# Another timetable for expert pairs, gathers and sums, and split weights kept at chunk turns

## The chip, the cores and the metric

The kernel runs on one core of a Trainium2 chip. Its metric is the device time in microseconds; the figure is the median of several runs. Engines are named as in the profile: PE (matmul), PEld (weight load of PE), DVE, ACT, POOL and SP, which only issues DMA.

## What is computed

One transformer layer on x of 2 x 1024 tokens of 512: modulated layer norm, attention with 16 heads, residual, a second modulated layer norm, and a mixture of experts with 32 experts of width 352, four per token, 64 slots each, beside a shared expert of width 1408. The change touches the second half alone:

```python
probs = jax.nn.softmax(x @ Wr, axis=-1)
topw, topi = jax.lax.top_k(probs, K)
topw = topw / jnp.sum(topw, axis=-1, keepdims=True)
shared = silu(x @ Wsg) * (x @ Wsu) @ Wsd
shared = shared * jax.nn.sigmoid(x @ Wse)
...
g = silu(jnp.einsum('ech,ehf->ecf', xe, Wg))
u = jnp.einsum('ech,ehf->ecf', xe, Wu)
ye = jnp.einsum('ecf,efh->ech', g * u, Wd)
y_pair = ye[sel, posc] * (w * valid)[:, None]
out = shared.at[tok].add(y_pair)
```

The layer's result is x + gb * that sum.

## The kernel before

Everything here is in `finish`. The 2048 tokens are 16 tiles of 128 (TT) and four chunks (CH) of 512. The shared expert's width is 11 columns of 128 (FT). The shared loop has NS = 44 steps: step n is column j = n % 11 of chunk c = n // 11. To keep 32-bit precision with fp32r operands, each column's weights (gate, up and down, 128 x 1536, 768 KB) are split in a high part `w_h` (ACT, L1659) and a low part `w_l` (DVE, L1864); both have three slots, used as n % 3, and the raw weights `w_raw` have two. Every product is three matmuls (high x high, low x high, high x low). PE does in step n: gate of n (L1531, 12 matmuls), up of n (12), down of n-1 (L1545, 12, into four accumulators). ACT makes sil from gate and gu_h from gu, DVE makes gu = sil * up (L1996) and gu_l (L2000).

Between these stand three points per step, g = 3n, 3n+1 and 3n+2, on every engine: at a point each engine does whatever is placed there by hand. DVE does in step n: point 3n, the split for step n+1, gu, point 3n+1, gu_l, point 3n+2. ACT: the split for n+1, sil, point 3n, gu_h, points 3n+1 and 3n+2. What is placed at points:

- up to point 35 the projection, norm and routing of the second half of the tokens; DVE's route_first gives the mask (L1820) that PE's position matmuls (L1511) need; POOL scatters rows of the tokens to the experts' slots (L1430);
- the 16 expert pairs, each with four stages at four points in a row from STARTS[e]: stage 0 transposes the pair's tokens (L1557), 1 gate and up (L1566), 2 transposes the hidden rows (L1572), 3 down (L1580). SP loads the tokens of e+1 at stage 0 (L1283), gate and up weights of e+2 at stage 1 (L1287, 2816 KB), down weights of e+1 at stage 3 (L1291 and L1292, 1024 and 384 KB, one buffer), and stores the rows of e at stage 3 (L1296);
- after the last pair POOL clears two buffers and gathers each token tile's four rows from the experts' results (L1451, four per tile, buffers for four tiles);
- combine, 16 tiles in two halves each, at the points HALF_AT: the first half has ACT's weighted first row (L1665) and two DVE operations (L1871), the second one more of these, a product with gb (L1883) and for tiles 0 to 11 the sum with `rest` (L1887), which SP loads back from DRAM (L1300) and whose result it stores (L1377); tiles 12 to 15 are summed into `res` (L1890);
- at point 33c + 2 DVE's add_shared for the chunk just done: eight operations (L1901, L1905) that free the accumulators for the next chunk's down.

SP works in order too. Behind point 33c + 2, at the start of step 11c + 1, it stores the chunk's four residual tiles (L1305), and then, when the stores have landed, loads the next four (L1313). The first two rest loads are issued in step 34 behind these.

STARTS was 40 to 94 with gaps of three or four points, and HALF_AT 102 to 131:

```python
STARTS = [40 + (54 * e) // 15 for e in range(E // 2)]
HALF_AT = [LAST + 3 + (30 * h) // (2 * TT) for h in range(2 * TT)]
```

Of the kernel before, what the change touches and what calls it, by code (L numbers as in the profile page):

```python
# [29 lines left out]
P = 128  # L30
# [17 lines left out]
def ge(eng, sem, value):  # L48

    if isinstance(value, int) and value <= 0:  # L50
        return
    eng.wait_ge(sem, value)
# [1038 lines left out]
def finish(nc, x, mod_rows, ctx_t, wsh, wgu, wd_a, wd_b, x1_d, res_d, xe_d, ye_d, ident, late, ready, out):  # L1091
# [9 lines left out]
    TAIL = 34  # L1101
    STARTS = [40 + (54 * e) // 15 for e in range(E // 2)]
    GOT = 4
# [3 lines left out]
    ROWS = H2_ROWS  # L1107
    HALF_AT = [LAST + 3 + (30 * h) // (2 * TT) for h in range(2 * TT)]
    assert STARTS[-1] + 3 < LAST

    def pairs_at(g, t):
# [16 lines left out]
    with ExitStack() as ctx:  # L1128
# [115 lines left out]
        def rows(t, n=1):  # L1244
            return slice(t * P, (t + n) * P)
# [14 lines left out]
        def _(eng):  # L1260
# [15 lines left out]

            def load_shared(n):
                ge(eng, s_ws, n - 1)
                eng.dma_start(w_raw[:, n % 2], wsh[n % FT]).then_inc(s_wl[n % 2], 16)

# [17 lines left out]
            def load_rest(t):  # L1298
                ge(eng, s_tot, t - 1)
                eng.dma_start(rest[t % 2], res_d[rows(t), :]).then_inc(s_rest[t % 2], 16)  # L1300

# [28 lines left out]
            def point(g):  # L1330
# [24 lines left out]
                for n in pairs_at(g, 3):  # L1355
                    if n == PR - 1:
                        eng.wait_ge(s_py, TT)
                        load_gu(0)
                if g == TAIL + 4:
                    wait_routed(eng)  # L1360
                    load_x(0)
                    load_down(0)
                    load_gu(1)
# [17 lines left out]
            for n in range(NS):  # L1381
                if n + 2 < NS:
                    load_shared(n + 2)
                if n % FT == 1 and n > FT:
                    store_res(n // FT - 1)
                    load_res(n // FT)
                if n == NS - FT + 1:
                    eng.wait_ge(s_e1, E // 2 - 1)
                    for t in range(2):
                        load_rest(t)  # L1390
                for part in range(PTS):
                    point(PTS * n + part)
# [64 lines left out]
        def _(eng):  # L1457
# [59 lines left out]
            def gate_up(n, part):  # L1517
                bank, done, used = ((ps_g, s_g, s_sil), (ps_u, s_u, s_gu))[part]
                c, j = n // FT, n % FT
                eng.wait_ge(s_ws, n + 1)  # L1520
                if j == 0 and c == 0:
# [6 lines left out]
                for k in range(KT):  # L1528
                    col = part * D + k * P
                    for m, (w, h) in enumerate(((w_h, h2h), (w_l, h2h), (w_h, h2l))):  # L1530
                        mm = eng.matmul(bank[:], w[:, n % 3, col:col + P], h[:, k, c * HALF:(c + 1) * HALF],  # L1531
                                        start=(k == 0 and m == 0), stop=(k == KT - 1 and m == 2))
                mm.then_inc(done, 1)

            def down(n):
# [7 lines left out]
                for q in range(QC):  # L1543
                    for m, (g, w) in enumerate(((gu_h, w_h), (gu_h, w_l), (gu_l, w_h))):
                        mm = eng.matmul(acc[q][:], g[:, n % 2, q * P:(q + 1) * P], w[:, n % 3, 2 * D:3 * D],  # L1545
                                        start=(j == 0 and m == 0), stop=(j == FT - 1 and m == 2))
# [79 lines left out]
        def _(eng):  # L1626
# [29 lines left out]
            def split(n):  # L1656
                eng.wait_ge(s_wl[n % 2], 16 * (n // 2 + 1))
                ge(eng, s_dn, n - 2)
                eng.activation(w_h[:, n % 3], w_raw[:, n % 2], ACT.Copy).then_inc(s_wh, 1)  # L1659

# [70 lines left out]
        def _(eng):  # L1731
# [130 lines left out]
            def split(n):  # L1862
                eng.wait_ge(s_wh, n + 1)
                eng.tensor_tensor(w_l[:, n % 3], w_raw[:, n % 2], w_h[:, n % 3].bitcast(F32),  # L1864
                                  ALU.subtract).then_inc(s_ws, 1)
# [187 lines left out]
```

## Time and profile before

| what | us |
|---|---|
| median of 3 runs | 1328.24 |
| lowest and highest | 1326.18, 1328.42 |
| the profiled execution's own time | 1326.75 |
| its span, first to last instruction | 1325.0 |
| busy in it: PE, DVE, ACT, POOL | 1232.1 (93%), 772.0 (58%), 546.0 (41%), 532.7 (40%) |

The span is the profile's; 1.75 us lie around it. The mean granted clock of the execution was 0.959. The attention half takes until some 640 us; the shared loop runs from 714.1 to 1316.4 us. In the rows further down, "busy" is the union of an engine's instructions; a row of a timeline is start, duration, engine, line, operation, output and inputs, shapes, count, and in brackets the idle time before it and what ended it.

### The profile page before, as it was taken

The numbers are of one execution on the slowest core, as the hardware profiler recorded it, in microseconds if no ns is written. First come the engines' busy times: TensorE is split into PE (matmuls) and PEld (weight loads), VectorE is DVE, ScalarE is ACT, GpSimd is POOL, SyncE is SP. The second block draws the span as 40 slices with busy tenths as digits, with TensorE's granted clock in tenths as the row PEclk, the third lists the DMA queues.
The fourth block names the chain that finished last, engine by engine and source line by source line (L and its number), as shares of the span: only waits on it lengthen the run. The fifth ranks groups of instructions, "written<-read, shape, count | busy, mean of one in ns | idle before, by whom it ended". The sixth has DMA issues, their size and how long they took to land. (4 is left out here: it accounts for less than half of the span.)

```text
span 1325.0 us, 17369 instructions
## 1 busy us (share of the span) xinstructions
PE 1232.1 (93%) x6120; PEld 763.5 (58%) x6120; DVE 772.0 (58%) x1376; ACT 546.0 (41%) x925; POOL 532.7 (40%) x341
## 2 busy tenths in 40 slices
PE   4988999999999999999848999979999999995986
PEld 2774555555555555554227888866666565664774
DVE  6527666666666666667856877762222422324897
ACT  2520555555555555556614545432222222221432
POOL 2131466666666666557710353550000000025771
PEclk7995999999999999999977999999999999998998
DMA  7613223333332332223034583539878798827550
GB/s 259 225 47 82 57 66 73 74 73 73 73 73 66 74 73 65 65 66 119 18 103 136 197 265 115 175 128 387 321 298 322 274 378 331 330 111 260 173 172 32
DMA packets 79470, 206.40 MB, mean 156 GB/s; under 512 B 22902, under 2 KB 31734, under 8 KB 74520
## 3 DMA queue, kind: packets, MB, share of 16 engines
q1 hardware_dynamic: 68760, 195.80, 44.8%
q0 software_dynamic: 10624, 9.50, 2.5%
q8 instruction: 49, 0.80, 0.2%
q14 instruction: 37, 0.30, 0.1%
HBM read 163.71 MB, written 41.16 MB: 155 GB/s over the span
## 5 line engine op out<-in xcount | busy, mean ns | idle before, releaser
L767 POOL TENSOR_TENSOR acc<-probs 128x1024 f32<-128x1024 f32 x126 | 301.0, 2409 | 188.5 <-PE ps_o L861 185.4
L976 DVE TENSOR_REDUCE mx<-ps_s 128x1 f32<-128x512 f32 x512 | 317.3, 684 | 88.9 <-PE ps_s L813 87.5
L951 ACT ACTIVATE probs<-ps_t 128x512 f32<-128x512 f32 x512 | 271.1, 599 | 145.9 <-PE ps_t L831 126.2
L813 PE MATMUL ps_s<-stack 96*128 96x512 f32 x512 | 220.3, 453 | 5.6 <-issue 4.0
L831 PE MATMUL ps_t<-stack 98*128 98x512 f32 x512 | 206.5, 414 | 3.1 <-ACT probs L951 3.1
L813 PEld LDWEIGHTS ps_s<-stack 96*128 96x128 f32 x512 | 98.0, 196 | 102.6 <-DVE mx L976 62.4
L831 PEld LDWEIGHTS ps_t<-stack 98*128 98x128 f32 x512 | 96.3, 190 | 69.8 <-ACT probs L951 41.3
L842 PE MATMUL ps_o<-probs,v_all 128*32 128x512 f32 x1024 | 136.4, 605 | 0.0
L1443 POOL MEMSET e_gu<- 128x4096 f32 x1 | 3.5, 3522 | 274.2 <-PE ps_b L1566 274.2
L1726 ACT ACTIVATE gu_h<-gu 128x512 fp32r<-128x512 f32 x44 | 27.8, 632 | 171.9 <-DVE gu L1996 171.9
L1430 POOL DMA_INDIRECT xe_d<-h,slot_i x64 | 73.4, 1147 | 58.9 <-DVE slot_i L1860 41.8
L1864 DVE TENSOR_TENSOR ws_l<-ws_raw,ws_h 128x1536 fp32r<-128x1536 f32 x44 | 77.1, 1752 | 32.4 <-ACT ws_h L1659 32.4
L1531 PE MATMUL ps_gate<-h2h,ws_h 128*128 128x512 f32 x176 | 74.5, 423 | 21.9 <-DVE ws_l L1864 19.7
L1911 DVE TENSOR_TENSOR e_h<-e_sil,ps_b 128x352 f32<-128x352 f32 x16 | 8.3, 521 | 139.7 <-ACT e_sil L1677 139.7
L1451 POOL DMA_INDIRECT e_gu<-ye_d,slots x64 | 74.3, 1161 | 37.5 <-issue 19.5
L1545 PE MATMUL ps_acc<-ws_h,gu_h 128*128 128x512 f32 x176 | 73.2, 416 | 4.9 <-DVE gu_l L2000 2.7
L1659 ACT ACTIVATE ws_h<-ws_raw 128x1536 fp32r<-128x1536 f32 x44 | 65.3, 1484 | 24.7 <-PE ps_acc L1545 13.4
L967 DVE TENSOR_TENSOR part<-ps_s,part 128x512 fp32r<-128x512 f32 x32 | 22.0, 692 | 89.3 <-ACT part L924 89.3
L1531 PE MATMUL ps_up<-h2h,ws_h 128*128 128x512 f32 x176 | 71.4, 406 | 0.0
L1531 PE MATMUL ps_gate<-h2h,ws_l 128*128 128x512 f32 x176 | 71.0, 404 | 0.0
L1531 PE MATMUL ps_gate<-h2l,ws_h 128*128 128x512 f32 x176 | 71.0, 403 | 0.0
L1545 PE MATMUL ps_acc<-ws_l,gu_h 128*128 128x512 f32 x176 | 70.7, 402 | 0.0
(240 smaller groups left out, 2053.5 us busy)
## 6 DMA issues: line engine op xcount, KB each, us to landing
e_gu<-in_wgu SPq DMA_DIRECT2D x16, 2816.0 KB, 10.3
ws_raw<-in_wsh SPq DMA_DIRECT2D x44, 768.0 KB
stack<-part SPq DMA_DIRECT2D x184, 128.0 KB, 2.3
e_da<-in_wd_a SPq DMA_DIRECT2D x16, 1024.0 KB, 6.0
e_db<-in_wd_b SPq DMA_DIRECT2D x16, 384.0 KB, 7.5
x_sb<-in_x SPq DMA_DIRECT2D x16, 256.0 KB, 4.2
wm<-in_wmod SPq DMA_DIRECT2D x4, 1024.0 KB, 7.2
xe_d<-zero SPq DMA_DIRECT2D x16, 256.0 KB, 9.0
```

Of the source, the lines that this page charges most:

```text
L767: eng.tensor_tensor(acc[:, hd, :], old, new, ALU.add).then_inc(s_add[hd], 1)
L813: eng.matmul(bank(what), stack[0:STACK, u % SLOTS3, hd, qt * P:(qt + 1) * P], stack[0:STACK, u % SLOTS3, 2 + hd, cc * HALF:(cc + 1) * HALF ...
L831: eng.matmul(ps_t[tile % BANKS][:], stack[:, u % SLOTS3, 2 + hd, kt * P:(kt + 1) * P], stack[:, u % SLOTS3, hd, cc * HALF:(cc + 1) * HALF] ...
L842: mm = eng.matmul(ps_o[HN * g:HN * (g + 1), 0, :], v_all[:, QT * (u // NI) + kt, head:head + HN], probs[:, (QT * u + kt) % RING, hd, cc * ...
L951: eng.activation(probs[:, (QT * u + kt) % RING, hd, cc * HALF:(cc + 1) * HALF], ps_t[tile % BANKS][:], ACT.Exp, scale=SCALE).then_inc(s_ex, 1)
L976: eng.tensor_reduce(mx[:, u % 2, at, cc:cc + 1], bank(("S", u, m)), AX.X, ALU.max)\
L1430: eng.indirect_dma_start(out=xe_d, out_offset=index, in_=h2[:, q, r], in_offset=None, bounds_check=SLOTS - 1, oob_is_err=False).then_inc(s ...
L1451: eng.indirect_dma_start(out=got[t % GOT][k], out_offset=None, in_=ye_d, in_offset=bass.IndirectOffsetOnAxis(ap=slots[:, t, k:k + 1], axis=0),
L1531: mm = eng.matmul(bank[:], w[:, n % 3, col:col + P], h[:, k, c * HALF:(c + 1) * HALF], start=(k == 0 and m == 0), stop=(k == KT - 1 and m ...
L1545: mm = eng.matmul(acc[q][:], g[:, n % 2, q * P:(q + 1) * P], w[:, n % 3, 2 * D:3 * D], start=(j == 0 and m == 0), stop=(j == FT - 1 and m ...
L1659: eng.activation(w_h[:, n % 3], w_raw[:, n % 2], ACT.Copy).then_inc(s_wh, 1)
L1864: eng.tensor_tensor(w_l[:, n % 3], w_raw[:, n % 2], w_h[:, n % 3].bitcast(F32), ALU.subtract).then_inc(s_ws, 1)
```

## The change

STARTS becomes 42, 45, ... 87: one pair per step from step 14 on, with the four stages at 3n, 3n+1, 3n+2 and the next step's 3n. The 32 halves of the combine start at point 95 and have 36 places, so one half stands at each point but for every ninth, up to point 129. The first two rest loads go out at point 92 (GATHER), with a wait for the stores of their tiles. Odd chunks walk the columns backwards (column FT-1-p at place p), so that the first three columns of a chunk are the last three of the one before; their split weights are kept in the three slots, and the nine loads and splits for steps 11 to 13, 22 to 24 and 33 to 35 are left out. SLOT gives a step's slot, LOADS the 35 steps that load and split.

```diff
@@ -1099,14 +1099,30 @@
     SLOT_LEN = 5
     SWITCH = 7
     TAIL = 34
-    STARTS = [40 + (54 * e) // 15 for e in range(E // 2)]
+    STARTS = [42 + PTS * e for e in range(E // 2)]
+    GATHER = STARTS[-1] + 5
     GOT = 4
     REST = TT - QC
     LAST = PTS * FT * (CH - 1)
     STEPS = 14
     ROWS = H2_ROWS
-    HALF_AT = [LAST + 3 + (30 * h) // (2 * TT) for h in range(2 * TT)]
+    HALF_AT = [GATHER + 3 + (36 * h) // (2 * TT) for h in range(2 * TT)]
     assert STARTS[-1] + 3 < LAST
+
+
+    KEPT = 3
+    SLOT = []
+    for n in range(NS):
+        c, p = divmod(n, FT)
+        SLOT.append(n % KEPT if n < KEPT else SLOT[n - 1 - 2 * p] if p < KEPT and c else SLOT[n - KEPT])
+    LOADS = [n for n in range(NS) if n < FT or n % FT >= KEPT]
+
+    def column(n):
+        c, p = divmod(n, FT)
+        return p if c % 2 == 0 else FT - 1 - p
+
+    def loads_to(n):
+        return sum(1 for m in LOADS if m <= n)
 
     def pairs_at(g, t):
 
@@ -1274,9 +1290,9 @@
             def load_table(n, b, dst, done):
                 eng.dma_start(dst[:], mod_rows[n][b:b + 1, :].to_broadcast([P, D])).then_inc(done, 16)
 
-            def load_shared(n):
-                ge(eng, s_ws, n - 1)
-                eng.dma_start(w_raw[:, n % 2], wsh[n % FT]).then_inc(s_wl[n % 2], 16)
+            def load_shared(i):
+                ge(eng, s_ws, i - 1)
+                eng.dma_start(w_raw[:, i % 2], wsh[column(LOADS[i])]).then_inc(s_wl[i % 2], 16)
 
             def load_x(e):
                 ge(eng, s_e0, e)
@@ -1297,6 +1313,7 @@
 
             def load_rest(t):
                 ge(eng, s_tot, t - 1)
+                eng.wait_ge(s_rst, 16 * QC * (t // QC + 1))
                 eng.dma_start(rest[t % 2], res_d[rows(t), :]).then_inc(s_rest[t % 2], 16)
 
             def store_res(c):
@@ -1356,6 +1373,10 @@
                     if n == PR - 1:
                         eng.wait_ge(s_py, TT)
                         load_gu(0)
+                if g == GATHER:
+                    eng.wait_ge(s_e1, E // 2 - 1)
+                    for t in range(2):
+                        load_rest(t)
                 if g == TAIL + 4:
                     wait_routed(eng)
                     load_x(0)
@@ -1379,15 +1400,11 @@
                             load_rest(t + 2)
 
             for n in range(NS):
-                if n + 2 < NS:
-                    load_shared(n + 2)
+                if n + 1 in LOADS and loads_to(n + 1) < len(LOADS):
+                    load_shared(loads_to(n + 1))
                 if n % FT == 1 and n > FT:
                     store_res(n // FT - 1)
                     load_res(n // FT)
-                if n == NS - FT + 1:
-                    eng.wait_ge(s_e1, E // 2 - 1)
-                    for t in range(2):
-                        load_rest(t)
                 for part in range(PTS):
                     point(PTS * n + part)
             for q in range(QC):
@@ -1517,7 +1534,7 @@
             def gate_up(n, part):
                 bank, done, used = ((ps_g, s_g, s_sil), (ps_u, s_u, s_gu))[part]
                 c, j = n // FT, n % FT
-                eng.wait_ge(s_ws, n + 1)
+                eng.wait_ge(s_ws, loads_to(n))
                 if j == 0 and c == 0:
                     eng.wait_ge(s_h2h, QC)
                     eng.wait_ge(s_h2l, QC)
@@ -1528,7 +1545,7 @@
                 for k in range(KT):
                     col = part * D + k * P
                     for m, (w, h) in enumerate(((w_h, h2h), (w_l, h2h), (w_h, h2l))):
-                        mm = eng.matmul(bank[:], w[:, n % 3, col:col + P], h[:, k, c * HALF:(c + 1) * HALF],
+                        mm = eng.matmul(bank[:], w[:, SLOT[n], col:col + P], h[:, k, c * HALF:(c + 1) * HALF],
                                         start=(k == 0 and m == 0), stop=(k == KT - 1 and m == 2))
                 mm.then_inc(done, 1)
 
@@ -1542,7 +1559,7 @@
                     ge(eng, s_tmp, QC * c)
                 for q in range(QC):
                     for m, (g, w) in enumerate(((gu_h, w_h), (gu_h, w_l), (gu_l, w_h))):
-                        mm = eng.matmul(acc[q][:], g[:, n % 2, q * P:(q + 1) * P], w[:, n % 3, 2 * D:3 * D],
+                        mm = eng.matmul(acc[q][:], g[:, n % 2, q * P:(q + 1) * P], w[:, SLOT[n], 2 * D:3 * D],
                                         start=(j == 0 and m == 0), stop=(j == FT - 1 and m == 2))
                 mm.then_inc(s_dn, 1)
 
@@ -1654,9 +1671,12 @@
                 eng.activation(ese[:], ps_r[:, :, E], ACT.Exp, scale=-1.0).then_inc(s_ex, 1)
 
             def split(n):
-                eng.wait_ge(s_wl[n % 2], 16 * (n // 2 + 1))
+                if n not in LOADS:
+                    return
+                i = LOADS.index(n)
+                eng.wait_ge(s_wl[i % 2], 16 * (i // 2 + 1))
                 ge(eng, s_dn, n - 2)
-                eng.activation(w_h[:, n % 3], w_raw[:, n % 2], ACT.Copy).then_inc(s_wh, 1)
+                eng.activation(w_h[:, SLOT[n]], w_raw[:, i % 2], ACT.Copy).then_inc(s_wh, 1)
 
             def first_row(t):
                 eng.wait_ge(s_got[t % GOT], 16 * TOPK * (t // GOT + 1))
@@ -1860,8 +1880,11 @@
                 eng.tensor_copy(slot_i[:, q], slotf[:]).then_inc(s_sl, 1)
 
             def split(n):
-                eng.wait_ge(s_wh, n + 1)
-                eng.tensor_tensor(w_l[:, n % 3], w_raw[:, n % 2], w_h[:, n % 3].bitcast(F32),
+                if n not in LOADS:
+                    return
+                i = LOADS.index(n)
+                eng.wait_ge(s_wh, i + 1)
+                eng.tensor_tensor(w_l[:, SLOT[n]], w_raw[:, i % 2], w_h[:, SLOT[n]].bitcast(F32),
                                   ALU.subtract).then_inc(s_ws, 1)
 
             def combine(t, half):
```

## Rows read from the trace of the kernel before

**Rows 1.** stretches: start:end, length, PE PEld DVE ACT POOL busy, clock, DMA, GB/s

```profile
902.03:1193.80 291.77, 291.77 (x1467) 182.03 (x1466) 81.65 (x113) 74.96 (x104) 7.05 (x2) 1.00 0.81 304
1201.94:1316.39 114.45, 91.99 (x373) 72.92 (x371) 89.46 (x117) 34.46 (x45) 68.14 (x60) 0.90 0.47 153
```

**Rows 2.** PE's waits from 836 to 1320: us in total, times, longest

```profile
PE ps_gate L1531 <- DVE ws_l L1864: 19.7, 5, 14.9
PE ps_a L1557 <- DMA part<-xe_d: 4.0, 1, 4.0
...
PE ps_acc L1545 <- DVE part L1901: 2.2, 1, 2.2
PE ps_a L1511 <- DVE mask L1820: 1.4, 1, 1.4
```

**Rows 3.** stretches as in rows 1, behind idles of 2.22 and 0.75 us

```profile
878.20:881.60 3.40, 3.40 (x9) 2.69 (x10) 2.84 (x3) 0.52 (x1) 2.49 (x3) 0.55 0.57 207
...
1253.20:1256.60 3.40, 3.40 (x15) 2.82 (x16) 3.33 (x6) 2.61 (x3) 2.79 (x3) 1.00 0.42 161
```

**Rows 4.** a full step, a bare step, the stretch with DMA queue fullest

```profile
1024.38:1041.35 16.97, 16.97 (x90) 10.26 (x89) 6.99 (x11) 3.96 (x6) 0.00 (x0) 1.00 0.79 297
...
1235.92:1244.08 8.16, 8.16 (x38) 6.76 (x36) 7.95 (x11) 3.14 (x4) 6.33 (x7) 1.00 0.67 216
...
1057.90:1077.00 19.10, 19.10 (x99) 12.51 (x99) 4.19 (x6) 4.15 (x6) 0.00 (x0) 1.00 1.00 363
```

**Rows 5.** timeline in step 11: up's last matmul, then DVE's gu

```profile
865.62 0.39 PE L1531 MATMUL ps_up<-h2l,ws_h 128*128 128x512 f32 x1
...
866.75 0.68 DVE L1996 TENSOR_TENSOR gu<-sil,ps_up 128x512 f32<-128x512 f32 x1
```

**Rows 6.** DVE in step 34: the first of the eight, and what follows

```profile
1202.14 0.75 DVE L1901 SCALAR_TENSOR_TENSOR part<-ps_acc,sgate,gbt 128x512 f32<-128x512 f32 x1 [0.58 <-PE ps_acc L1545]
...
1208.07 0.75 DVE L1871 SCALAR_TENSOR_TENSOR part<-e_gu,wtop,part 128x512 f32<-128x512 f32 x1
```

**Rows 7.** timeline of SP at the first and the second turn

```profile
878.80 1.81 SPq L1305 DMA_DIRECT2D res_d<-res  x4
883.02 1.21 SPq L1313 DMA_DIRECT2D res<-x_d  x2
...
1044.36 2.37 SPq L1305 DMA_DIRECT2D res_d<-res  x4
1055.97 1.75 SPq L1313 DMA_DIRECT2D res<-x_d  x4
```

**Rows 8.** the 16 loads of e_db (L1292)

```profile
DMA to landing us min/median/max: 6.1/7.5/16.1
```

**Rows 9.** timeline of DVE in the last chunk: halves, split, gu, gu_l

```profile
1245.67 1.54 DVE L1871 SCALAR_TENSOR_TENSOR part<-e_gu,wtop,part 128x512 f32<-128x512 f32 x2 [1.31 <-ACT part L1665]
...
1249.85 1.57 DVE L1871 SCALAR_TENSOR_TENSOR part<-e_gu,wtop,part 128x512 f32<-128x512 f32 x2
1251.35 1.75 DVE L1864 TENSOR_TENSOR ws_l<-ws_raw,ws_h 128x1536 fp32r<-128x1536 f32 x1
1253.02 0.67 DVE L1996 TENSOR_TENSOR gu<-sil,ps_up 128x512 f32<-128x512 f32 x1
1253.61 0.74 DVE L1871 SCALAR_TENSOR_TENSOR part<-e_gu,wtop,part 128x512 f32<-128x512 f32 x1
...
1255.72 0.68 DVE L2000 TENSOR_TENSOR gu_l<-gu,gu_h 128x512 fp32r<-128x512 f32 x1
```

**Rows 10.** chain: expert 15's down; gathers: the first, the last 42, all landings

```profile
1188.23 2.73 PE ps_b L1580 x12
...
1194.57 1.08 POOL L1451 DMA_INDIRECT e_gu<-ye_d,slots  x1 [8.76 <-DMA ye_d<-part]
...
L1451 POOL DMA_INDIRECT e_gu<-ye_d,slots x42: 996/1083/1968, 1236.3 to 1296.6; - x42
...
DMA to landing us min/median/max: 2.1/3.8/7.0
```

## The prediction

> **What bounds the kernel now.** I read the page's engine totals (PE is the busiest, in the table above), then stretches of the feed-forward half, then who makes PE wait, then single rows. The profiled execution spans 1325.0 us; its own time is 1326.75 us. Step n of the shared loop is gate, up and the down of n-1, with points 3n, 3n+1 and 3n+2 behind them; step 0 starts at 714.1.
>
> Between 902.03 and 1193.80 PE is never idle: busy 291.77 of 291.77 us. From 1201.94 to 1316.39, in the last chunk, it is idle for 22.5 of 114.45 [rows 1], and then for the last 8.6. The waits name the releasers: 19.7 us for ws_l in five waits, the longest 14.9; 4.0 for expert 0's tokens; 2.2 for the shared sum's part; 1.4 for the mask [rows 2]. So the bound is PE in the middle and DVE in the last chunk (steps 33 to 43). A long idle also costs what follows it: in the 3.4 us behind the idle of 2.2 us the granted clock was 0.55 (0.5 is the level of 1.2 GHz, 1.0 that of 2.4), behind one of 0.75 us it was 1.00 [rows 3]. Half clock for 3.4 us costs 1.7 us.
>
> Unit prices: a bare step takes 8.16 us; one that holds all four stages of an expert pair 16.97 [rows 4]; so a pair is 8.81.
>
> **The change, part by part.**
>
> *Expert 0 goes from point 40 to 42.* Its transposes no longer stand behind up of step 13 but behind gate of step 14, some 5.4 us later (down of 12 and that gate, 2.72 each, a third of 8.16). The tokens were 4.01 us late, so they are there 1.4 us ahead. Saved: 4.01 + 1.7 of half clock = 5.7. Its down weights, asked for right behind the tokens, are needed some 17 us later and cannot be late next.
>
> *No split for step 12.* DVE did it (1.75 long, 1.67 of issue) right before gu of step 11, which starts at 866.75 though PE was done with up at about 866.1 [rows 5]; the mask follows. So 0.65 of the 1.4 us for the mask goes. The 2.2 us for the shared sum stays: the sum stands behind the same mask. Head of the expert stretch together: -6.35. The other splits left out in steps 10 to 24 (1.67 on DVE, 1.5 on ACT) lie beside a busy PE and are worth nothing; if that cover were gone, as in step 10 or 11, each would be worth 1.67 at most. Those for 33 to 35 count below.
>
> *One pair per step.* PE's work is the same and full steps are already idle-free, so the stretch up to step 33 keeps its length; the last pair merely ends in step 30 instead of 32. New is the load on DMA: 2816 + 1024 + 384 + 256 + 256 + 768 KB = 5.64 MB in 16.97 us is 332 GB/s, 16 steps on end. The trace has 363 GB/s with its queue full and PE still without an idle, and 297 in an ordinary full step [rows 4]. At 363 a step needs 15.5 us, so it fits. The Trainium skill (DMA: Bandwidth & Descriptors, Where 436 GB/s comes from) says that loads from HBM are held to some 358 GB/s per core. By that page a step needs 15.8 us, as an estimate, which leaves less room; the trace's 363 is a little over it, and the measurement decides.
>
> *The turn at step 23* is where the new pattern meets SP's order. SP stores the finished chunk's four tiles and loads the next residuals before point 69, and load_res waits until the stores have landed. Behind it are now queued expert 9's down weights, expert 8's row store and expert 10's tokens; PE's stage 3 of expert 9 waits for the weights. From T, the start of step 23: the eight operations of the shared sum take 5.9 us [rows 6] and start at T + 1 behind expert 8's copies, so SP stores at T + 7. In the first turn the residual loads went out 4.2 us after the first store, in the second 11.6, with expert loads in front [rows 7]. Now the gate and up load asked for at T - 6 is the last in front (2.88 MB, 8 us at 363 GB/s and some 3 of landing: T + 5), so I take 4.2: residual loads at T + 11.2, down weights at T + 13.0. Ahead and in them are 1.05 + 1.44 MB, 6.9 us at 363 GB/s, and 3.3 us of landing (the median of 7.5 us [rows 8] less 4 for the 1.44 MB): landed at T + 21.4 to 21.7. PE wants them at T + 16.97 + 2.72 = 19.7. Price +2.0. Bounds: nothing; or the longest landing of these weights, 16.1 us [rows 8], from T + 13.4: T + 29.5, 9.8 us and 1.7 of half clock, 11.5.
>
> *The last chunk.* It took from 1193.8 to 1316.39, 122.6 us, against 11 x 8.16 + 2.9 = 92.6 of PE work. The 14.9 us wait is DVE standing in the first combine for a rest load that SP issued only behind load_res. It now goes out at point 92; the wait added to it is for stores long landed, and nothing queued behind it is held. Late next is DVE's own work. I count it from the start of step 33 in issue spacings [rows 9]: first half of a combine 1.50, second 2.10, split 1.67, gu and gu_l 0.60 each; a first half right behind gu costs 1.39 more, as ACT must make gu_h and the first row (1.31 idle), gu_l right behind gu 0.78 more (my estimate: ACT's gu_h of 0.6 and two handovers). Tiles 2 to 15 remain: 14 x 3.60 = 50.4. Shared sum 5.9. Eight splits (36 to 43) 13.4. Eleven gu and gu_l 13.2. Three first halves behind gu 4.2, four gu_l behind gu 3.1. Sum 90.2. DVE can start at 4.2, when gate of 33 is done and ACT has made a first row. So gu_l of 43 is done at 94.4, and down of 43 ends at 94.5 + 2.9 = 97.4. PE alone would be there at 92.6: DVE sets the end by 4.8 us, and PE's wait for the shared sum in step 34 (2.1) lies inside that. Change: 97.4 - 122.6 = -25.2.
>
> *Gathers.* Expert 15's last matmul ended at 1190.96, and the first gather started 3.6 us later [rows 10]. Now that matmul is 5.4 us before step 31, so gathers start 1.8 us before it. They come every 1.47 us (42 in 60.3), so tile 3's last starts 22.1 us after the first; that is 5.9 us a tile, and a tile is needed every 6.1. With landings of 2.1 to 3.8 us, least and median, tile 3 is there 22.4 to 24.1 us into step 31, used at 16.3 + 8.95 = 25.3. Hidden by 1 to 3 us; uncovered, a late tile moves DVE one for one.
>
> *Tail*: unchanged, 8.6 us.
>
> Sum: 1325.0 - 6.35 + 2.0 - 25.2 = 1295.4; plus the 1.75 between span and own time 1297.2; the median of the runs shown lies 1.49 above the profiled execution: **1298.6 us**.
>
> **Rivals.** (a) *The turn costs its upper bound*, 11.5 instead of 2.0: 1308. For it: that landing was seen. Against: it stood behind 3.9 MB, this one stands behind 1.05. (b) *ACT paces DVE*: six more first halves meet the 1.39 us: +8, 1307. Against: one such wait a step is all that the trace has. (c) *Gathers are late*, the first tiles with landings of 7 us, the longest: tile 3 at 27.3, and it or the next moves DVE by 2 to 4 us: +3, 1302. (d) *Each gather loses a DVE operation's time*, 0.7 us: a tile takes 8.6, sixteen 138 us from about 1170, and with the last combine, down and tail the end is near 1325 + 3. Against: beside a busy DVE the median gather took 1.08 us, the shortest 1.00 [rows 10]. This is the rule of the Trainium skill (SBUF — State Buffer, SBUF: two separate sides) that a GpSimd DMA cannot write its descriptors while DVE holds the port pair they share. (e) *DVE does not bind and the turn is free*: 1292. (f) *Slower than before*: DMA cannot carry one pair per step. To lose all of the gain each of 16 steps must take 2.1 us more, 19.1 us, which is 295 GB/s; at 290 it is 1338. A loss of PE time starts below 332 GB/s, a slower kernel below 295; the 363 of the trace speaks against it. (g) *The kept slots free nothing on DVE that counts*: +5, 1303.
>
> **Chances.** Forecast 0.52; (a) 0.14; (b), (c), (g) and mixtures 0.21; (d) 0.01; (e) 0.10; (f) 0.02. The range 1290 to 1309 takes in (a), (e) and what lies between. Faster by over 0.2% (about what a measurement of this kernel can tell from no change) 0.97, within 0.01, slower 0.02.
>
> **What would show it.** The waits of 4.0 for tokens and of 14.9 for ws_l gone; full steps of 16.97; one PE wait for e_db at stage 3 of expert 9 in step 24, of 0 to 3 us; in the last chunk DVE without gaps but for ACT's first rows, PE waits under 1 us for ws_l and one of some 2 at the first down of chunk 3; gathers from just before step 31. Wrong if steps 14 to 30 hold DMA waits elsewhere, if ACT waits for gathers, or if the turn holds more than 5 us.

## The result, and the profile after

The changed kernel takes 1316.3 us (median of four runs, 1314.5 to 1317.8) against 1327.7 for the one before on the same chip: a ratio of 0.9915, interval 0.9898 to 0.9932. It is faster by 11.4 us; against the 1328.2 shown 29.6 were forecast. Its profiled execution spans 1315.0 us, 1316.8 with what lies around it, so the span is to be held against the 1295.4 of the sum: 19.6 us more.

First the page of the changed kernel (busy time, share of the span, instructions):

```profile
span 1315.0 us, 17344 instructions
...
PE 1228.8 (93%) x6120; PEld 761.5 (58%) x6120; DVE 756.7 (58%) x1367; ACT 534.9 (41%) x916; POOL 531.2 (40%) x341
```

PE's work has not changed; DVE has some 15 us less, the splits left out. Then PE's waits of the changed kernel from 700 to 1310 (us in total, times, longest), the answer to [rows 2]:

```profile
PE ps_a L1583 <- ACT part L1691: 13.3, 1, 13.3
PE ps_acc L1562 <- DVE part L1924: 5.6, 2, 3.4
PE ps_b L1597 <- DMA e_db<-in_wd_b: 2.1, 1, 2.1
...
PE ps_gate L1548 <- DVE ws_l L1887: 0.6, 3, 0.2
...
PE ps_a L1528 <- DVE mask L1840: 0.6, 1, 0.6
```

The 19.7 us of ws_l waits are down to 0.6, the 4.0 for tokens is gone, the mask's 1.4 is 0.6, and there is one short wait for e_db: much as forecast. The first row is new. PE waits 13.3 us for ACT's copy of expert 0's rows, in step 14. Stretches of the changed kernel put a price on each place (start:end, length, PE PEld DVE ACT POOL busy, clock, DMA, GB/s): step 14; the nine full steps 15 to 23; step 24 with the turn; steps 25 to 30 and most of 31; the last chunk up to the end of down of 43.

```profile
890.28:919.42 29.14, 15.88 (x76) 10.02 (x75) 3.48 (x4) 3.55 (x5) 0.00 (x0) 0.77 0.66 243
919.42:1072.06 152.64, 152.64 (x785) 92.30 (x784) 38.08 (x59) 34.73 (x51) 0.00 (x0) 1.00 0.84 316
1072.10:1092.90 20.80, 18.66 (x89) 10.73 (x88) 4.19 (x6) 4.37 (x6) 0.00 (x0) 0.92 1.00 387
...
1092.90:1194.00 101.10, 101.10 (x508) 63.02 (x507) 26.45 (x36) 27.18 (x36) 12.79 (x7) 1.00 0.73 273
1205.34:1306.40 101.06, 96.26 (x409) 77.03 (x407) 86.06 (x114) 33.12 (x44) 59.86 (x52) 0.98 0.44 142
```

Nine steps in 152.64 us are 16.96 each, without an idle. Step 14 took 29.14 us, of which PE was idle for 13.26, and the granted clock was 0.77 in it. Step 24 took 20.80. The last chunk took 101.1 instead of before's 122.6. So the changed kernel gave back in one step, 14, more than half of what its end gained.

Who held ACT in step 14? ACT's timeline in the changed kernel (start, length, line, operation, idle before and its releaser):

```profile
888.61 0.63 ACT L1746 ACTIVATE gu_h<-gu 128x512 fp32r<-128x512 f32 x1 [2.90 <-DVE gu L2019]
907.19 1.48 ACT L1679 ACTIVATE ws_h<-ws_raw 128x1536 fp32r<-128x1536 f32 x1 [17.95 <-DMA ws_raw<-in_wsh]
908.58 0.58 ACT L1742 ACTIVATE sil<-ps_gate 128x512 f32<-128x512 f32 x1
909.06 0.59 ACT L1691 ACTIVATE part<-ps_a 128x512 f32<-128x512 f32 x1
```

and in the kernel before:

```profile
893.38 0.60 ACT L1671 ACTIVATE part<-ps_a 128x512 f32<-128x512 f32 x1 [3.72 <-PE ps_a L1557]
902.15 0.46 ACT L1677 ACTIVATE e_sil<-ps_a 128x352 f32<-128x352 f32 x1 [8.17 <-PE ps_b L1566]
905.52 1.49 ACT L1659 ACTIVATE ws_h<-ws_raw 128x1536 fp32r<-128x1536 f32 x1 [2.91 <-DMA ws_raw<-in_wsh]
```

Before, expert 0's copy came ahead of the split and the raw weights landed at 905.5 with ACT held for 2.9 us and PE for nothing. Now the split stands ahead of the copy, and ACT waited 18 us for it to start. SP's timeline in the changed kernel shows why the weights were late:

```profile
884.18 1.74 SPq L1330 DMA_DIRECT2D res<-x_d  x4
889.98 0.32 SPq L1299 DMA_DIRECT2D part<-xe_d  x1
890.35 0.43 SPq L1307 DMA_DIRECT2D e_da<-in_wd_a  x1
890.82 0.42 SPq L1308 DMA_DIRECT2D e_db<-in_wd_b  x1
891.29 0.42 SPq L1303 DMA_DIRECT2D e_gu<-in_wgu  x1
891.76 0.99 SPq L1295 DMA_DIRECT2D ws_raw<-in_wsh  x2
```

The raw weights are asked for last, behind 256 + 1024 + 384 + 2816 KB of expert loads. They landed 15.4 us after their issue.

### The profile page after: what moved, and what is told of

It reads as the page before. It is cut to its first block and busy times, and to the rows that moved or that the text cites. A ratio compares the mean times of both kernels' runs of the same rounds, so it can differ in the third digit from the quotient of the medians.

```text
span 1315.0 us, 17344 instructions
## 1 busy us (share of the span) xinstructions
PE 1228.8 (93%) x6120; PEld 761.5 (58%) x6120; DVE 756.7 (58%) x1367; ACT 534.9 (41%) x916; POOL 531.2 (40%) x341
## 5 line engine op out<-in xcount | busy, mean ns | idle before, releaser
L813 PEld LDWEIGHTS ps_s<-stack 96*128 96x128 f32 x512 | 98.1, 196 | 102.1 <-DVE mx L976 62.4
L2019 DVE TENSOR_TENSOR gu<-sil,ps_up 128x512 f32<-128x512 f32 x44 | 30.1, 685 | 124.7 <-PE ps_up L1548 95.9
L1887 DVE TENSOR_TENSOR ws_l<-ws_raw,ws_h 128x1536 fp32r<-128x1536 f32 x35 | 61.4, 1755 | 33.0 <-ACT ws_h L1679 33.0
L1679 ACT ACTIVATE ws_h<-ws_raw 128x1536 fp32r<-128x1536 f32 x35 | 52.0, 1486 | 59.4 <-PE ps_acc L1562 38.7
```

The costliest lines, as they stand in the source:

```text
L813: eng.matmul(bank(what), stack[0:STACK, u % SLOTS3, hd, qt * P:(qt + 1) * P], stack[0:STACK, u % SLOTS3, 2 + hd, cc * HALF:(cc + 1) * HALF ...
L1887: eng.tensor_tensor(w_l[:, SLOT[n]], w_raw[:, i % 2], w_h[:, SLOT[n]].bitcast(F32), ALU.subtract).then_inc(s_ws, 1)
```

## The experiments

All ratios are against the kernel before, run on the same chip; but not all series ran on one chip, so a difference of two medians here is good to about 1 us (the kernel before had medians of 1326.8 to 1327.7). Two theories stood after this reading. *Order*: PE waits for a copy that stands in ACT's order behind a split whose raw weights stand in SP's order behind the expert loads. *Rate*: one pair per step is too much for DMA, and the wait shows up first where the pattern begins; then it would move and not go. Lesser rivals were the kept slots, and how the turn and the last chunk are to be read.

**1. The raw weights of step 15 asked for early.** The rest of the changed kernel stays.

```diff
-                if n + 1 in LOADS and loads_to(n + 1) < len(LOADS):
+                if n == FT - 1:
+                    load_shared(loads_to(n) + 1)
+                elif n != FT + 2 and n + 1 in LOADS and loads_to(n + 1) < len(LOADS):
                     load_shared(loads_to(n + 1))
```

> The changed kernel with one load moved: the raw shared weights of step 15 are asked for at the start of step 10, when their buffer is free, and no longer at the start of step 13 behind expert 0's tokens, down weights and expert 1's gate and up weights. Theory (order): the 13.3 us wait of PE in step 14 is ACT standing in the split for step 15, 18.0 us for raw weights that landed at 907.2 behind 4.4 MB of expert loads, with expert 0's copy behind it in ACT's order. Then the wait goes, and the half clock behind it (13.7 us from 899.7, some 1.6 us of work lost after the wait): step 14 from 29.15 to 14.2, the kernel from 1316.3 to 1301 to 1302. Rival (rate): the expert loads alone are too much at this place, expert 1's gate and up weights land at 905.3 and later loads behind them; then a wait of about the same length comes back within steps 14 to 16, and the time stays above 1310.

Measured 1303.9 us, ratio 0.9822 (0.9806 to 0.9839), span 1303.3: 12.4 us faster than the changed kernel. ACT's timeline of this kernel:

```profile
889.56 1.49 ACT L1681 ACTIVATE ws_h<-ws_raw 128x1536 fp32r<-128x1536 f32 x1 [1.37 <-PE ps_acc L1564]
892.22 0.60 ACT L1744 ACTIVATE sil<-ps_gate 128x512 f32<-128x512 f32 x1 [1.17 <-PE ps_gate L1550]
894.32 0.60 ACT L1693 ACTIVATE part<-ps_a 128x512 f32<-128x512 f32 x1 [1.50 <-PE ps_a L1576]
```

The split waits for no DMA, the copy for PE alone. Step 14 takes 15.7 us instead of 29.1, and steps 15 to 23 stay at 16.96: the wait was not moved but is gone, at the same load per step in steps 15 to 23. That points to order and not to rate. The 15.7 still hold one wait of PE, for expert 0's tokens, which in the changed kernel had come in time:

```profile
893.63 0.66 PE L1576 MATMUL ps_a<-ident,part 128*128 128x128 f32 x4 [1.44 <-DMA part<-xe_d]
```

Of the 13.5 us step 24 took 3.6 back (24.4 long, its e_db wait 4.4), which leads to experiments 6 and 9; with the tokens' wait, that is why the run missed the 1301 to 1302 expected.

**2. Expert 0 back at point 40, the others as changed.**

```diff
-    STARTS = [42 + PTS * e for e in range(E // 2)]
+    STARTS = [40] + [42 + PTS * e for e in range(1, E // 2)]
```

> The changed kernel with expert pair 0 back at points 40 to 43, the others at 45, 48 and so on. All loads stay where they are in SP's order. Theory (order): the copy of expert 0's transposed tokens is again in front of the split for step 15 on ACT, and its gate and up matmuls cover a part of the late load; the 13.3 us wait goes, that of 4.0 us for the tokens in step 13 comes back with its 1.7 us of half clock: 1305 to 1309. Rival (rate): the time does not move by more than 4 us from 1316.

Measured 1306.8 us, 0.9848 (0.9832 to 0.9865). The raw weights are no earlier (the split starts at 904.94), yet expert 0's copy is again ahead of the split on ACT (892.97; the split's idle is 2.57), and the 13.3 us are gone; the tokens' wait of the kernel before is back (4.7). So the move that the prediction counted as a saving of 5.7 us was, with all the rest of the new timetable around it, a loss of some 9.5: 1316.3 against 1306.8 (ratios 0.9915 and 0.9848).

**3. The new timetable without kept slots.** All splits are made again; chunks run forwards.

```diff
-    LOADS = [n for n in range(NS) if n < FT or n % FT >= KEPT]
+    SLOT = [n % 3 for n in range(NS)]
+    LOADS = list(range(NS))
...
-        return p if c % 2 == 0 else FT - 1 - p
+        return p
```

> The changed kernel with its timetable alone: all 44 steps load and split their weights in three slots in turn, columns always forwards. Theory (order): the wait in step 14 is there all the same, 12 to 14 us, since the raw weights of step 15 are again asked for behind the expert loads. The last chunk has three more splits on DVE (5.0 us) and the head 0.65: 1316.3 becomes 1318 to 1322. Rival (kept slots): the wait in step 14 comes from the kept slots and the loads left out; then it goes here and the time falls to 1302 to 1306.

Measured 1318.7 us, 0.9938 (0.9922 to 0.9955). PE's first waits in this kernel:

```profile
PE ps_a L1584 <- ACT part L1692: 10.7, 1, 10.7
PE ps_acc L1563 <- DVE part L1925: 6.4, 2, 4.2
PE ps_b L1598 <- DMA e_db<-in_wd_b: 4.0, 1, 4.0
```

ACT's wait stays, so it comes from the timetable and not from the kept slots. The medians differ by 2.4 us from the changed kernel's, but the intervals of the two ratios overlap, so that the kept slots gain anything is not clear of noise. In the profiles 0.8 is the mask (0.65 forecast) and 0.8 the last chunk (101.8 against 101.1); steps 14 (27.1 here, 29.1 there) and 24 (23.7 against 20.8) differ more than that. The 0.8 of the last chunk is not to be relied on either: five kernels with the same code there (the changed one and experiments 1, 2, 6 and 9) took 101.1, 100.4, 99.4, 100.5 and 101.0 us.

**4. Kept slots with the old timetable.** Places and rest loads are before's.

```diff
-    STARTS = [42 + PTS * e for e in range(E // 2)]
+    STARTS = [40 + (54 * e) // 15 for e in range(E // 2)]
...
-    HALF_AT = [GATHER + 3 + (36 * h) // (2 * TT) for h in range(2 * TT)]
+    HALF_AT = [LAST + 3 + (30 * h) // (2 * TT) for h in range(2 * TT)]
```

> The kernel before with the kept weights alone: 35 loads and splits, old STARTS and HALF_AT, rest loads in step 34 as before. Theory (order): the load of step 15 is late as in the kernel before, but expert 0's first two stages stand in front of it in ACT's order; no wait of PE for it. Worth 0.65 us in front, and in the last chunk the 14.9 us wait for the rest load stays, since PE needs the gu behind it instead of the split: 1325 to 1327.5 against 1327.7. Rival (kept slots): a wait of over 10 us appears in steps 13 to 15, and the time rises to 1335 or more.

Measured 1324.6 us, 0.998 (0.997 to 0.999): 2.2 us less than the 1326.8 of the kernel before in the same series. DVE still stands in the first combine for its rest load (DVE's timeline of this kernel):

```profile
1224.72 0.69 DVE L1910 TENSOR_TENSOR part<-part,e_gu 128x512 f32<-128x512 f32 x1 [11.54 <-DMA e_gu<-res_d]
1225.33 0.68 DVE L2019 TENSOR_TENSOR gu<-sil,ps_up 128x512 f32<-128x512 f32 x1
```

but with step 35's weights kept PE runs further and waits, for 10.8 us, at up for gu of that step. Kept slots moved the wait from ws_l to gu and took 4.1 us off it. Of that 1.4 was lost again in step 13, where expert 0's tokens were later (a wait of 5.1 us, 4.0 before).

**5. Only the rest loads early,** in the kernel before.

```diff
+                eng.wait_ge(s_rst, 16 * QC * (t // QC + 1))
...
+                if g == LAST - 1:
+                    eng.wait_ge(s_e1, E // 2 - 1)
+                    for t in range(2):
+                        load_rest(t)
...
-                if n == NS - FT + 1:
-                    eng.wait_ge(s_e1, E // 2 - 1)
-                    for t in range(2):
-                        load_rest(t)
```

> The kernel before with nothing but the first two rest loads moved from step 34 to point 98. Theory (order): the 14.9 us wait of PE in step 35 is SP's order and goes whole, with the half clock behind it, but DVE then paces all of the last chunk at 9.4 us a step against PE's 8.2, so that waits for ws_l of 0.5 to 3 us a step come back: from 1326.8 to 1313 to 1316. Rival (DVE busy anyway): the wait only hides DVE's own lag, and the time falls by less than 6 us.

Measured 1318.7 us, 0.9935 (0.9917 to 0.9953). The last chunk fell by 7.5 us to 115.1, where more had been expected. The wait of 14.9 is gone, but seven for ws_l with 10.0 in total and one for gu_l of 2.7 take its place: with the old places all halves stand within 30 points, beside all the splits. Taking away one long stall is worth only what lies before the next late thing, here half of it. Against the kernel before on the same chip the run is 8.9 us faster, kept slots alone 2.2. No run has these two together with the old places, so whether their gains add is not shown; both act on the same 30 us by which the last chunk of before exceeds PE's 92.6.

**6. The turn behind expert 9's loads** (experiment 1, and at step 23 SP stores and reloads residuals behind that step's points).

```diff
-                if n % FT == 1 and n > FT:
+                if n % FT == 1 and n > FT and n != 2 * FT + 1:
...
+                if n == 2 * FT + 1:
+                    store_res(1)
+                    load_res(2)
```

> As the run with the early load of step 15, and at the second turn SP stores the residuals of the finished chunk and loads the next behind the points of step 23 instead of in front of them. Theory (order): the wait for e_db in step 24 (4.4 us there, 2.1 in the changed kernel) goes with its half clock: 1303.9 becomes 1297.5 to 1299. Rival (rate): the DMA queue is full there, the wait only moves to a load of step 24 or 25 and the time falls by less than 2 us.

Measured 1303.2 us, 0.9813 (0.9796 to 0.983): nothing against experiment 1. The e_db wait is now in step 25 and 5.7 us long. SP's timeline of this kernel:

```profile
1053.94 0.33 SPq L1303 DMA_DIRECT2D e_gu<-in_wgu  x1
1054.32 2.39 SPq L1322 DMA_DIRECT2D res_d<-res  x4
1068.59 1.74 SPq L1330 DMA_DIRECT2D res<-x_d  x4
1070.38 0.43 SPq L1295 DMA_DIRECT2D ws_raw<-in_wsh  x1
1070.85 0.43 SPq L1307 DMA_DIRECT2D e_da<-in_wd_a  x1
1071.33 0.43 SPq L1308 DMA_DIRECT2D e_db<-in_wd_b  x1
```

By the signs given beforehand this is the rival: the wait moved by a step, and the time did not fall. But the timeline shows another cause than a full DMA. The stores went out right behind a 2.88 MB load, and the residual loads, which wait for them to land, 14.3 us after the stores; some 12 of these SP stood still. All that is queued behind waited along: expert 10's down weights went out only at 1070.9. So the remedy was wrong, and rate is not yet excluded; experiment 9 tells them apart.

**7. The shared sum ahead of the combine halves** (experiment 6, and on DVE).

```diff
-                for h in halves_at(g):
-                    combine(h // 2, h % 2)
                 ...
+                for h in halves_at(g):
+                    combine(h // 2, h % 2)
```

> As the run with the residual traffic behind step 23, and at the turn points DVE does the shared sum in front of the half of the combine instead of behind it. The sum then no longer stands behind the gather of tile 3, on whose landing ACT waited 2.3 us, nor behind that half (1.5 us). Theory of the prediction (DVE sets the end of the last chunk): PE's wait of 3.2 us in step 34 shrinks to 0.5 at most but DVE has the same work, so only the wait for the gather is won, 0 to 1.5 us. Rival (PE sets it, waits add up): the whole wait and its half clock are won, 4 to 5 us.

Measured 1302.6 us, 0.9816 (0.9799 to 0.9832), span 1299.0. Its profile shows the last chunk at 98.4 us, against 100.5: PE's wait in step 34 falls to 0.7, and DVE runs on. Against experiment 6 the runs give 0.6 us and the span 4.4. The 98.4 is below all five last chunks listed in experiment 3, and experiment 10 repeats it (98.1), so the chunk did get shorter; how much of the 2.1 is real stays open.

**8. Less work on DVE** (experiment 6 without one of the weighted adds).

```diff
-                add(3)
-                eng.wait_ge(s_sum, 4 * t + 3)
-                eng.tensor_tensor(total[g], total[g], gbt[:, t // (TT // B)], ALU.mult).then_inc(s_sum, 1)
+                eng.tensor_tensor(total[g], total[g], gbt[:, t // (TT // B)], ALU.mult).then_inc(s_sum, 2)
```

> As the run with the residual traffic behind step 23, with the third of the three weighted adds on DVE left out for every tile, so the sum of the fourth expert's rows is missing from the output: 12 of the 14 tiles' worth fall in the last chunk, 0.78 us each, some 11 us of DVE work. Theory of the prediction (DVE sets the end by about 5 us): the last chunk falls from 100.3 us by 3 to 6 us and PE's waits for ws_l and gu_l of 0.2 to 0.6 us go; the 3 us wait for the shared sum stays or shrinks by 1. Rival (PE sets it): less than 2 us.

Measured 1301.3 us, ratio 0.9801 (0.9783 to 0.9819), the last chunk 99.8, 0.7 less, which is within the spread listed in experiment 3. If DVE alone set the end, a chunk with that much less on DVE (10.8 us, experiments 10 and 11) should have come near PE's 92.6. PE waits 2.9 us for ws_l once: raw weights that SP issued only behind its third turn, late for the split; and 2.0 us for the shared sum. SP's wait at its third turn stood beside DVE. Hence the next three.

**9. Stores at the turn, loads a step later** (experiment 1; load_res(2) goes from step 23 to the start of step 24, when the stores have long landed).

```diff
                 if n % FT == 1 and n > FT:
                     store_res(n // FT - 1)
-                    load_res(n // FT)
+                    if n != 2 * FT + 1:
+                        load_res(n // FT)
+                if n == 2 * FT + 2:
+                    load_res(n // FT)
```

> As the run with the early load of step 15; at the second turn SP stores the residuals at the start of step 23 as in the changed kernel, but loads the next ones at the start of step 24. Theory (SP stands in a landing): what held the down weights in all runs so far was SP waiting for the residual stores to land (14.3 us when put behind step 23, behind 2.9 MB), not the number of bytes; a whole step later the stores have landed and nothing waits. The wait for e_db of 2.1 to 5.7 us goes with its half clock: steps 24 and 25 both 17.0, from 1303.9 to 1296.5 to 1300. Rival (rate): the residual loads in front of the weights delay them by their own bytes, a wait of 2 us or more stays in step 24 or 25, and the time stays above 1301.

Measured 1296.7 us, 0.9767 (0.9751 to 0.9783): 7.2 us less than experiment 1, whose step 24 was 7.4 over a full step. SP's timeline and two stretches of this kernel:

```profile
1046.47 1.78 SPq L1322 DMA_DIRECT2D res_d<-res  x4
1048.30 0.57 SPq L1307 DMA_DIRECT2D e_da<-in_wd_a  x1
1048.91 0.64 SPq L1308 DMA_DIRECT2D e_db<-in_wd_b  x1
...
1054.56 1.78 SPq L1330 DMA_DIRECT2D res<-x_d  x4
```

```profile
1053.00:1070.00 17.00, 17.00 (x89) 10.26 (x87) 4.19 (x6) 4.36 (x6) 0.00 (x0) 1.00 1.02 404
1047.70:1064.70 17.00, 17.00 (x89) 10.30 (x88) 4.19 (x6) 4.35 (x6) 0.00 (x0) 1.00 1.01 382
```

The same bytes go through the same queue with PE busy for 17.00 of 17.00 us. So the turn's price was SP's order and not the rate. Two things changed at once, though: expert 9's down weights no longer stand behind SP's wait, nor behind the residual loads themselves. SP's timeline of experiment 1 shows both:

```profile
1047.50 1.79 SPq L1322 DMA_DIRECT2D res_d<-res  x4
1051.72 2.11 SPq L1330 DMA_DIRECT2D res<-x_d  x4
```

Behind its last store SP stood 2.4 us, and the residual loads took another 2.1 to issue and put 1.05 MB in front. PE's wait was 4.4 us, so the standing alone doesn't make up all of it. No run separates the two.

**10. Both later turns so, and the sum first** (as in experiment 7; here the change against experiment 9).

```diff
-                    if n != 2 * FT + 1:
+                    if n < 2 * FT:
                         load_res(n // FT)
-                if n == 2 * FT + 2:
+                if n > 2 * FT and n % FT == 2:
                     load_res(n // FT)
```

> As the run with the residual loads a step later, now at the third turn too, and with the shared sum in front of the half of the combine. With the sum first the last chunk took 98.4 us in the run before, with DVE nearly gap-free, against the 97.4 of the prediction. Theory of the prediction (DVE sets the end): the last chunk stays at 97 to 99 us, 2 to 3 below the 100.4 with the sum behind: 1293 to 1298. Rival (raw weights late behind SP's wait): the waits for ws_l of 0.6 and 1.0 us go and the last chunk comes to 95 to 96.

Measured 1294.6 us, 0.9749 (0.9732 to 0.9765), span 1292.8. It leaves nothing out and is 21.7 us faster than the changed kernel. The last chunk is 98.1.

**11. The same without that weighted add** (left out as in experiment 8).

> As the run with both turns mended and the sum first, with the third weighted add of every tile on DVE left out, so the fourth expert's rows are missing from the output. In the earlier run with this add left out other waits (2.0 us for the shared sum, 2.9 for raw weights that came late behind SP's wait at the third turn, 1.7 of half clock) had taken DVE's place. Theory of the prediction (DVE sets the end once those are gone): the last chunk comes to 93 to 95 us, 3 to 5 below the run with all adds, and PE's waits in steps 35 to 43 are under 0.5 us in sum. Rival (handovers between engines set it): it stays within 1.5 us of that run.

Measured 1288.3 us, 0.9708 (0.9692 to 0.9724), span 1285.7. The last chunk of experiment 11, then that of 10:

```profile
1184.10:1277.10 93.00, 92.92 (x409) 76.31 (x407) 75.12 (x100) 33.49 (x44) 61.46 (x52) 1.00 0.47 155
```

```profile
1186.05:1284.10 98.05, 94.96 (x409) 75.78 (x407) 85.88 (x114) 32.80 (x44) 60.09 (x52) 1.00 0.45 146
```

With 10.8 us of DVE work gone the chunk is 5.1 us shorter and PE is busy in all but 0.1 of it. So once SP's waits are away, DVE sets the end by 5 us; with PE alone the chunk takes 93.0.

## Why the prediction was right or wrong

The direction was right, the size was not: 1298.6 forecast, range 1290 to 1309, measured 1316.3. Of the 19.6 us of span that are missing, step 14 holds 14.9 (29.1 against 14.2, which is a bare step of 8.16 and three of a pair's four stages), step 24 1.9, the last chunk 3.6; 0.8 came back ahead of step 33.

**The step that failed** is "Expert 0 goes from point 40 to 42". It says "Saved: 4.01 + 1.7 of half clock = 5.7. Its down weights, asked for right behind the tokens, are needed some 17 us later and cannot be late next." The tokens did come in time and these down weights were not late. But the step asked only what expert 0 needs, and not what it is now queued behind. Between points 40 and 42 stands ACT's split for step 15, whose raw weights SP asks for behind 4480 KB of expert loads; moving the copy behind it made PE wait for weights that it needed only a step later. The 13.26 us of wait and the half clock behind it (granted 0.50 over 3.7 us of busy PE, 1.85 us lost) are 15.1; without them step 14 took 14.0 in experiments 6, 7, 8 and 11. The trace of before had the row: the split's own 2.91 us of idle at 905.5, harmless there. Experiments 1 and 2 take the wait away by either end of that chain, 3 clears the kept slots, and 1 and 2, idle-free from there to step 23, clear the rate. "Wrong if steps 14 to 30 hold DMA waits elsewhere" is what happened, by way of ACT.

The other half of the step, that the tokens come 1.4 us ahead, was partly luck. SP asks for them when POOL's last scatter has landed, 19.8 to 20.5 us after the start of step 12 in the changed kernel and in experiments 1, 6, 9 and 10, however fast PE got through that step. In the changed kernel PE had lost time at half clock in step 12; in experiments 1, 9 and 10, where it had not (step 12 took 10.8 us), PE reached them early and waited 1.4, 0.5 and 1.3 us.

**No split for step 12**: right. The mask's wait went from 1.4 to 0.6, and experiment 3 with that split has 1.4 again. The shared sum's 2.2 stayed.

**One pair per step**: right. Steps are 16.96 us and without idle, at 316 GB/s over nine of them (the three in which the kept weights need no load lower it) and 387 in step 24 (404 in experiment 9). Rival (f) had no part in it. The Trainium skill's figure for loads from HBM is some 358 GB/s per core (DMA: Bandwidth & Descriptors, Where 436 GB/s comes from). The 404, and the 363 of the trace before, count stores too. But in step 14 of the changed kernel, where SP had only loads on their way, the trace lies above it, with 391 GB/s over 13 us:

```profile
893.00:906.00 13.00, 3.44 (x18) 2.50 (x15) 0.00 (x0) 0.00 (x0) 0.00 (x0) 0.76 1.01 391
```

Here the measurement decides; the 332 wanted were below either.

**The turn**: the mechanism and the place were right. From the start of step 23 the residual loads went out at 11.1 and the down weights at 13.1 us (11.2 and 13.0 forecast), and there was one wait for e_db of 2.1 us where 2.0 was forecast. The size was short by the half clock behind it, which [rows 3] had shown for an idle of 2.2 us and the sum left out. Stretches of the changed kernel, behind that wait and behind the wait for the shared sum in the last chunk:

```profile
1077.20:1080.60 3.40, 3.34 (x8) 1.11 (x10) 0.00 (x0) 0.00 (x0) 0.00 (x0) 0.50 1.05 451
...
1224.00:1227.40 3.40, 3.40 (x10) 2.66 (x9) 2.67 (x5) 1.56 (x3) 2.52 (x3) 0.50 0.72 268
```

The forecast added up SP's wait for the stores, the residual loads in front and the landing. Experiment 9 shows that the first two together were the price and could be had for nothing; experiment 6 shows that the wait alone grows to 14.3 us when the stores stand behind a large load. So the 2.1 held for one place in the queue: in the profiles of experiments 1 and 2, with the same code at this turn, PE waited 4.4 and 2.9 us.

**The last chunk**: 101.1 against 97.4, where before took 122.6, so 21.5 of the 25.2 us came. That DVE sets the end by 4.8 us over PE's 92.6 was measured as 5.1 (98.1 against 93.0 in experiments 10 and 11), and experiment 10 is within 0.7 of the forecast; its DVE has just the three idles of 1.31 us and the four of 0.70 that the sum counts with. The other 2.9 us of the changed kernel are mostly DVE standing for ACT's first rows where it does not in experiment 10. The two places on ACT, in steps 34 and 35:

```profile
1214.87 0.72 ACT L1685 ACTIVATE part<-e_gu,wtop 128x512 f32<-128x512 f32 x1 [2.48 <-DMA e_gu<-ye_d,slots]
...
1235.08 0.72 ACT L1685 ACTIVATE part<-e_gu,wtop 128x512 f32<-128x512 f32 x1 [1.10 <-DMA out<-part]
```

and what DVE made of the second:

```profile
1235.84 1.54 DVE L1894 SCALAR_TENSOR_TENSOR part<-e_gu,wtop,part 128x512 f32<-128x512 f32 x2 [2.53 <-ACT part L1685]
```

In the first, tile 3's last gather started at 1208.9 and was there 5.9 us later, where I had counted with up to 3.8 (rival (c), in small); DVE stood 1.2 us, and the shared sum was held back to 1217.1. Part of the miss is in how I counted: the view's landings, at most 5.1 us here, are shorter than these 5.9, so they don't start where the gather starts, and I had added them there. In the second, ACT waited for an output store that SP issued only behind its third turn, and DVE stood 2.5 instead of 1.3 us. This one I had not thought of: it is SP's wait once more.

PE's wait for the sum, 3.4 us, lies inside DVE's lag, as I said, even with the half clock behind it. Step 34 lost 4.1 us in experiment 2 (12.3 long) and 1.0 in experiment 10 (9.1), but their last chunks differ by 1.2 only (99.4 and 98.1).

**Gathers**: the first went out at 1187.0, 2.0 us before step 31 (1.8 forecast). The group of them in the changed kernel, shortest, median and longest in ns:

```profile
L1468 POOL DMA_INDIRECT e_gu<-ye_d,slots x64: 995/1094/2297, 1187.0 to 1283.0; - x64
```

The median was 1.08 us before and is 1.09. Rival (d) would have shown as some 0.7 us more for each. By the port rule of the Trainium skill (SBUF — State Buffer, SBUF: two separate sides) descriptor writes wait while DVE holds the pair of ports that both share. This trace shows no such loss in the median; that DVE's operations here take that pair at all, no run shows.

**The other rivals.** (a) fell: the turn cost 3.9, not 11.5. (b) was not seen as a bound of its own. (g), that the kept slots free nothing on DVE that counts, may be nearer the truth than I allowed for: they gave 0.8 us in the last chunk, within its scatter. **The medians**: I added 1.49 us because the median of three runs lay above the profiled one; after, it lies 0.4 below its own. That was scatter, and worth 1.9 us against me the other way.

The range was too narrow for want of a case in which a move meets a new neighbour. All bounds in it were of things the change names.

## What to carry to other kernels

When an operation is moved by a point or two, list for every in-order engine what it now stands behind, and for each of these when its data land, even where the trace shows a short idle that costs nothing today: that idle is the price waiting to be paid. On a queue that one engine issues in order, put a wait for a store's landing, and the loads that need it, where the stores have long landed, not in front of loads that are needed soon (7.2 us here). A stall taken away is worth the distance to the next late thing, so look for what is next late before putting a price on it: here 14.9 us of wait gave 7.5 when taken away alone.

## What the chip showed that I had not expected

The same idle of 2.2 us can be followed by either level of the clock. In step 12 the same wait for the shared sum (2.1 to 2.2 us) was followed by half clock in the changed kernel and by full clock in experiment 1. The changed kernel, then experiment 1:

```profile
879.30:882.70 3.40, 3.40 (x10) 2.63 (x9) 0.69 (x1) 0.97 (x2) 2.60 (x3) 0.50 0.84 294
```

```profile
878.00:882.00 4.00, 3.70 (x16) 3.10 (x17) 2.13 (x4) 1.23 (x2) 3.08 (x4) 1.00 0.57 200
```

Steps 12 and 13 took 11.9 and 8.6 us in the one and 10.8 and 8.2 in the other, though the two kernels differ there only in when SP asks for one load; experiments 10 and 11, which are the same up to there, took 10.8 and 12.1 for step 12. Nor was the gain kept: PE then waited 1.4 us for expert 0's tokens, and steps 12 to 14 together took 34.6 us in experiment 1 and 34.5 in experiment 6, where step 12 took 11.9. And the four stores of a finished chunk (1.05 MB) took between 4.2 us (the second turn of the changed kernel) and 14.3 us (experiment 6, right behind a load of 2.88 MB) from the first issue until SP went on; it was 5.8 at the first turn, with no expert load in front.
